# Dense attention with two heads to a step and their values products alternating between the two column halves of TensorE

### What is the reference?

```python
K = (x @ Wk + bk).reshape(N, HEADS, DK)          # 8 heads of 32
Q = (x @ Wq + bq).reshape(N, HEADS, DK)
V = (x @ Wv + bv).reshape(N, HEADS, DV)
att = jnp.exp(jnp.einsum('ehd,ehd->eh', Q[receivers], K[senders]) / sqrt(DK))
denom = jax.ops.segment_sum(att, receivers, num_segments=N)
msg = (att / denom[receivers])[:, :, None] * V[senders]
agg = jnp.zeros((N, HEADS, DV)).at[receivers].add(msg)
out = jax.nn.relu(agg).reshape(N, HEADS * DV)
out = jax.nn.relu(jax.nn.relu(out @ Wa + ba) @ Wf + bf)
return x + out                                   # x is the layer norm of the stage's input
```

### What does the change do?

Heads go in pairs. The loops are written out in full: 40 steps, each a block of 125 senders for two heads.

- **Scores** are issued in three parts: 1024 columns of the first head (two products into banks 3 and 4), the 226 remaining columns of both heads (two products into bank 5), and 1024 columns of the second head (banks 6 and 7). Each part waits for the exponentials of the step before, since there is one set of banks. ScalarE takes three exponentials a step, of 1024, 2 x 226 and 1024 columns.
- **Values**: for each of the three spans a product of the first head (partitions 0 to 63) and one of the second (64 to 127), alternately.
- **Buffers**: six weight buffers (three steps) in place of four. Four lie in `nT`, which the layer norm left there; two are new.
- **Eviction**: one ScalarE instruction of 128 partitions a pair into `raw`, from where SP spreads four pieces into `aggT` and `den` by transfers.
- **Loads**: `qs` and `ks` hold four heads. SP issues the loads of four heads at the block's start, and those of a later pair once the scores two pairs back are done. The first scores of a pair wait for both heads.
- **Values' layout**: `vs` is filled once. VectorE writes the biased values of all heads straight into it, in the projections, and POOL fills in the ones there. POOL's copies go.
- Since `nT` is overwritten, **xT + nT** moves from VectorE in the output layers to one POOL instruction in the counting block.

The diff, cut to its core:

```diff
-        va = sm("va", [B, NB, HV], F32)
+        vs = sm("vs", [B, NB, H, 2 * DH], F32)
...
                 pool_ranges(pool)
+                pool.memset(vs[:, :, :, DH:], 1.0)
...
-                    dve.tensor_tensor(va[:, b, :], c.ps[0:B, 6 + b % 2, 0:HV], c.p("bv", rows=B), ALU.add)\
-                        .then_inc(s_ve, 1)
+                    dve.tensor_tensor(vs[:, b, :, 0:DH], by_head(c.ps[0:B, 6 + b % 2, 0:HV]),
+                                      by_head(c.p("bv", rows=B)), ALU.add).then_inc(s_ve, 1)
...
         with nc.Block() as block:
+            @block.gpsimd
+            def _(pool):
+                pool.tensor_tensor(c.xT[:, :, :], c.xT[:, :, :], c.nT[:, :, :], ALU.add)
...
+        PAIRS, SLOTS, AHEAD = H // 2, 6, 2
+        STEPS = PAIRS * NB
...
+                def spread(pair):
+                    sp.wait_ge(s_raw, pair + 1)
+                    for y in range(2):
+                        head = 2 * pair + y
+                        rows = slice(head % 4 * DH, head % 4 * DH + DH)
+                        for to, r in ((aggT, y * 2 * DH), (den, y * 2 * DH + DH)):
+                            sp.dma_start(to[rows, head // 4, :], raw[r:r + DH, pair % 2, :])\
+                                .then_inc(s_out[pair % 2], 16)
+                for head in range(4):
+                    stack(head)
+                for pair in range(PAIRS):
+                    if pair + 2 < PAIRS:
+                        sp.wait_ge(s_sc, (pair + 1) * NB * 3)
+                        for y in range(2):
+                            stack(2 * pair + 4 + y)
+                    spread(pair)
...
+                def scores(t):
+                    pair, b = t // NB, t % NB
                     if b == 0:
+                        for y in range(2):
+                            head = 2 * pair + y
+                            pe.wait_ge(s_stk[head % 4], 128 * (head // 4 + 1))
+                    for i, part in enumerate(PARTS):
+                        if t:
+                            pe.wait_ge(s_ex, 3 * (t - 1) + i + 1)
...
+                def values(t):
+                    pair, b = t // NB, t % NB
+                    if b == 0 and pair:
+                        pe.wait_ge(s_raw, pair)
+                    pe.wait_ge(s_wt, 2 * t + 2)
                     for a, w in SPANS:
-                        mm = pe.matmul(sums(y, 0, a, w, 2 * DH), vs[:, y % 2, b, :], ex[:, at % EX, a:a + w],
-                                       start=(b == 0), stop=(b == NB - 1), skip_group_check=True)
+                        for y in range(2):
+                            mm = pe.matmul(c.psf[y * 2 * DH:y * 2 * DH + 2 * DH, a:a + w], vs[:, b, 2 * pair + y, :],
+                                           pair_weights(t)[:, y, a:a + w], start=(b == 0), stop=(b == NB - 1),
+                                           skip_group_check=True)
                     mm.then_inc(s_av, 1)
...
+                def take(pair):
+                    act.wait_ge(s_av, (pair + 1) * NB)
+                    if pair >= 2:
+                        act.wait_ge(s_out[pair % 2], 64 * (pair // 2))
+                    act.activation(raw[:, pair % 2, :], c.psf[:, 0:N], ACT.Copy).then_inc(s_raw, 1)
...
-                for k in range(KD):
-                    dve.tensor_tensor(c.xT[:, k, :], c.xT[:, k, :], c.nT[:, k, :], ALU.add).then_inc(s_x, 1)
-                dve.wait_ge(s_x, KD)
```

More of the change, by code:

```diff
@@ L446, in attention, with pair_weights, pair_scores @@
         hot.close()
[L452 to L461, removed]
-        scale = DH ** -0.5
[L464 to L473, removed]
+        PAIRS, SLOTS, AHEAD = H // 2, 6, 2
+        STEPS = PAIRS * NB
+        qs = sm("qs", [P, 4, N], F32R)
+        ks = sm("ks", [P, 4, N], F32R)
+        more = sm("more", [B, SLOTS - KD, N], F32)
+        raw = sm("raw", [P, 2, N], F32)
+        s_sc, s_ex, s_wt, s_av, s_raw = (c.sem("at_" + n) for n in ("sc", "ex", "wt", "av", "raw"))
+        s_stk = [c.sem(f"at_stk{i}") for i in range(4)]
+        s_out = [c.sem(f"at_out{i}") for i in range(2)]
+        scale = DH ** -0.5
+        MAIN = 2 * 512
+        REST = N - MAIN
+        PARTS = ("first", "rests", "second")
+        def pair_weights(t):
+            slot = 2 * t % SLOTS
+            return c.nT[0:B, slot:slot + 2, :] if slot < KD else more[:, :, :]
+        def pair_scores(part):
+            bank = {"first": 3, "rests": 5, "second": 6}[part]
+            return c.ps[0:B, bank, 0:2 * REST] if part == "rests" else c.psf[0:B, bank * 512:bank * 512 + MAIN]
         with nc.Block() as block:
@@ L519, in values @@
[L519 to L525, removed]
+                def scores(t):
+                    pair, b = t // NB, t % NB
+                    if b == 0:
+                        for y in range(2):
[4 more added lines that the diff above has]
+                            pe.wait_ge(s_ex, 3 * (t - 1) + i + 1)
+                        to = pair_scores(part)
+                        if part == "rests":
+                            runs = [(y, MAIN, REST, y * REST) for y in range(2)]
+                        else:
+                            runs = [(i // 2, a, 512, a) for a in range(0, MAIN, 512)]
+                        for y, a, w, at in runs:
+                            head = 2 * pair + y
+                            mm = pe.matmul(to[:, at:at + w], ks[:, head % 4, b * B:b * B + B],
+                                           qs[:, head % 4, a:a + w], start=True, stop=True, skip_group_check=True)
+                        mm.then_inc(s_sc, 1)
@@ L529, in values @@
                     mm.then_inc(s_av, 1)
[L530 to L542, removed]
+                for t in range(AHEAD):
+                    scores(t)
@@ L544, in _ @@
+                for t in range(STEPS):
+                    if t + AHEAD < STEPS:
+                        scores(t + AHEAD)
+                    values(t)
             @block.scalar
             def _(act):
[L546 to L566, removed]
@@ L570, in _ @@
+                take(PAIRS - 1)
             @block.vector
             def _(dve):
[L572 to L575 removed]
+                for t in range(STEPS):
+                    for y in range(2):
+                        dve.wait_ge(s_ex, 3 * t + y + 2)
+                        to = pair_weights(t)[:, y, :]
+                        dve.tensor_tensor(to, to, count[:, t % NB, :], ALU.mult)\
```

54 lines of the change are left out of this document (21 added, 33 removed).

### What did one profiled run look like?

How to read it: one execution, slowest core, us unless ns; L and a number is a source line. 1 busy time by engine, 2 the same in 40 slices (tenths; PEclk the granted TensorE clock), 3 DMA queues, 4 the chain that set the end, 5 groups by cost and what they waited for, 6 DMA issues and landing times. The chain is left out here.

```text
span 2542.7 us, 36977 instructions
## 1 busy us (share of the span) xinstructions
PE 2261.7 (89%) x12779; PEld 1696.9 (67%) x12779; DVE 1381.0 (54%) x1918; ACT 1076.3 (42%) x1527; POOL 565.2 (22%) x531
## 2 busy tenths in 40 slices
PE   6988899977894999999998667999999995799998
PEld 3544343435553999999997653899865553699998
DVE  5488444463322666666664033555531126999997
ACT  1000354522101666666665010677711113776765
POOL 0000000000074222222221722788700002200000
PEclk8999999988796999999999888999999997999999
DMA  2100211101203888888885632788730003000000
GB/s 85 71 0 0 61 41 41 40 25 54 91 2 92 264 283 282 282 283 285 282 282 171 170 109 88 197 204 201 200 117 0 1 0 149 1 1 1 0 0 41
DMA packets 108685, 285.86 MB, mean 112 GB/s; under 512 B 47686, under 2 KB 53813, under 8 KB 98848
## 3 DMA queue, kind: packets, MB, share of 16 engines
q1 hardware_dynamic: 42848, 194.50, 23.2%
q0 software_dynamic: 65728, 89.97, 13.4%
HBM read 240.44 MB, written 43.65 MB: 112 GB/s over the span
## 5 line engine op out<-in xcount | busy, mean ns | idle before, releaser
L1760 PE MATMUL ps<-ft,kw 128*128 128x125 f32 x2880 | 343.1, 279 | 36.4 <-DVE ft L1685 23.3
L1760 PEld LDWEIGHTS ps<-ft,kw 128*128 128x128 f32 x2880 | 331.2, 193 | 50.5 <-DVE ft L1685 29.9
L1070 DVE TENSOR_TENSOR wl<-wexp,wh 128x2048 fp32r<-128x2048 f32 (+1 forms) x128 | 225.1, 1759 | 162.2 <-ACT wh L992 162.2
L944 PE MATMUL ps<-xh,wh 128*128 128x234 f32 x1024 | 287.6, 281 | 2.2 <-DVE xl L1083 2.2
L944 PE MATMUL ps<-xh,wl 128*128 128x234 f32 x1024 | 283.3, 277 | 0.0
L944 PE MATMUL ps<-xl,wh 128*128 128x234 f32 x1024 | 282.9, 276 | 0.0
L1254 POOL DMA_INDIRECT pg<-prows,srcI x170 | 215.4, 1267 | 57.2 <-issue 39.2
L992 ACT ACTIVATE wh<-wexp 128x2048 fp32r<-128x2048 f32 (+1 forms) x128 | 190.9, 1492 | 63.3 <-DVE gates L1063 63.3
L944 PEld LDWEIGHTS ps<-xh,wh 128*128 128x128 f32 x1024 | 197.7, 193 | 2.6 <-DVE xl L1083 2.6
L944 PEld LDWEIGHTS ps<-xh,wl 128*128 128x128 f32 x1024 | 198.3, 194 | 0.0
L944 PEld LDWEIGHTS ps<-xl,wh 128*128 128x128 f32 x1024 | 198.1, 193 | 0.0
(11 more groups left out here) (242 smaller groups left out, 4075.0 us busy)
## 6 DMA issues: line engine op xcount, KB each, us to landing
wexp<-wexp_d SPq DMA_DIRECT2D x64, 1024.0 KB, 7.5
wexp<-wexp_d SPq DMA_DIRECT2D x64, 512.0 KB, 6.5
yrows<-y SPq DMA_DIRECT2D x64, 468.0 KB
attr<-attr_d SPq DMA_DIRECT2D x42, 250.0 KB, 5.5
kw<-kw_d SPq DMA_DIRECT2D x2, 4608.0 KB, 19.6
qs<-qk SPq DMA_DIRECT2D x36, 156.2 KB, 3.8
ks<-qk SPq DMA_DIRECT2D x36, 156.2 KB, 4.1
whh<-whh_d SPq DMA_DIRECT2D x1, 3072.0 KB, 10.2
```

The source lines that it names most:

```text
L944: mm = pe.matmul(c.ps[:, 2 + 2 * s + w, m * CAP:m * CAP + CAP], lhs[:, s, a:a + P], rhs[:, s, k, :], start=(k == 0 and n == 0), stop=(k == ...
L1070: dve.tensor_tensor(wl[:, s, part], wexp[:, s, part], wh[:, s, part].bitcast(F32), ALU.subtract)\
L1760: mm = pe.matmul(out[:, m * B:m * B + B], w[:, k, f, m * P:m * P + P], ft[:, f % RF, a:a + B], start=False, stop=False, skip_group_check=True)
```

### How fast was the old version?

| | |
|---|---|
| median of three runs | 2545.13 us |
| the profiled execution | 2544.39 us |
| its span, first to last instruction | 2542.7 us |
| TensorE, VectorE, ScalarE, POOL busy | 89%, 54%, 42%, 22% |
| projections, counting (approximately) | 42 to 101 us, 101 to 267 us |
| attention, from its first product to the next block | 275.0 to 530.4 us |
| mean granted TensorE clock, share of full speed | 0.950 |

### Faster or slower?

Change in run time: -3.4%.

The changed kernel takes 2456.65 us (median of four runs, 2455.89 to 2457.91), the kernel before 2544.99 on the same chip (four runs, 2540.64 to 2545.24). The ratio is 0.9657, 95% interval 0.9641 to 0.9674. The forecast was 2469 us in a range of 2446 to 2539: sign and mechanism hold, and the time is 12 us lower. The profiled execution took 2455.89 us, with a span of 2454.0.

A forecast was written before the change was run, and what follows sets the result against it. TensorE was taken to bound the attention stage. Start +8.9, loop -91.3, end +4.3 and POOL's addition +2 sum to -76.1 from 2544.39: 2468.3, with the median's 0.74 2469 us; range 2446 to 2539.

The forecast's parts named there:

- The idea: Attention loop: two heads' values products on separate column halves run side by side; TensorE at 4.02 us a step against 6.02.
- The rivals in which the halves take turns: Values one after the other, V = 4.34: 2535 us, chance 0.14; with 0.19 us per turn: 2573 us, chance 0.08.
- V: TensorE's values time in a step of two heads, six products in twelve passes; taken as 2.70 us.
- B1 can begin only with A2: Values: second head's first pass (B1) starts with first head's second (A2), in program order; 2.24 + 0.43 = 2.67 us.
- The rival of full overlap: Values of two heads in V = 2.24, second head not a pass late: 2450 us; counted within the mechanism's 0.75.
- the estimate of 2.73: Values: the skill's 0.79 of the ideal for three column groups, applied to two halves: V = 4.34 / 1.59 = 2.73.
- S: TensorE's scores time in a step of two heads, six products with one change of shape; taken as 1.32 us.
- The start: Attention's start: first scores at 281.0 (+6.0), first values 6.6 us later at 287.6; +8.9 us in all.
- The end: Attention's end: last eviction, four SP transfers and 0.3 take 7.0 us against 2.73 before; +4.3 us.
- POOL's addition: Sum xT + nT on POOL in the counting block, slowing VectorE's selections: +2 us, bounds nothing to about 13 us.
- The terms at nothing: 0 us each: VectorE's four dropped additions, POOL's memset of ones beside the index chain, biased values in 32-element pieces.
- The forecast's narrower range: Whole kernel, for the forecast's own mechanism alone, varying V, S and counting: 2448 to 2486 us.

### Why was the prediction right, and where its steps failed?

*The idea* held: a values product on half of the array leaves the other half free, and TensorE stays the bound, with ScalarE waiting for it, and VectorE for ScalarE, in every step. The rivals in which the halves take turns are out: twelve passes start in six pairs, not 0.43 us apart.

*V, the largest term,* failed in one step: "products begin in program order … B1 can begin only with A2, one pass late". They don't, and V is 2.26 and not 2.70: 40 x 0.44 = 17.6 of the 18.0 us by which the loop was shorter than predicted. The rival of full overlap had the right V. The Trainium skill, "TensorE: Matmul & The Clock Gate", section "Measured speedup vs the span model", has 2.38 times for three column tiles, and the estimate of 2.73 carried its 0.79 of the ideal over to two. Set against the 4.34 estimated for one head after the other, 2.26 is 1.92 times, 0.96 of the ideal, so for two halves the measurement decides against 2.73.

*S* was 1.32 and is 1.34. *The start* was 13.8 and 6.6 us and is 14.2 and 6.5. *The end* was 7.0 and is 6.5. These came from the transfers' landing times and from a step-by-step count of what stands ahead, and they hold.

*POOL's addition* failed: "+2", taken from the earlier trace rows as "Five such pieces", measures 10.7 at SP's first load. Of these 9.3 lie between the counting's first and last product; the other 1.4 come before it, and the counting began anywhere from 102.1 to 104.5 in kernels that are alike up to there. Beside the kernel whose one difference is the addition's place, it is 10.9 of the counting and 11.7 of the time. The price from the row was right for a scaling of 1024 elements, and wrong for one addition of 5000: length and inputs both matter, and the term should have gone near its upper bound of 13. The Trainium skill, "SBUF — State Buffer", section "SBUF: two separate sides", has the loser of the shared port pair block fully for the whole instruction; the trace agrees here (10.71 beside 10.91), and disagrees only for the short scaling (1.10 beside 3.3). "The trace disagrees" was said of the rule on the strength of another kind of instruction.

*The terms at nothing* hold. After the attention VectorE waits 11.23 us for the layers, where it waited 6.00 after 5.57 of additions, and the memset takes 2.31 us beside an index chain whose instructions last as long as before; the wait of TensorE that the earlier trace rows show as 1.8 us is 2.2.

The two failures pull against each other, -18 and +9, and so the time came out closer (12 us) than the larger of them; that is luck. The forecast's narrower range, 2448 to 2486, is also not the sum of the bounds named ahead of it: these add up to -23 and +26, that is 2446 to 2495. The measured time lies in either.

### What carries over to other kernels?

When a product fills only half of TensorE's columns, put a second, independent one on the other half and alternate, each with its own output partitions; keep TensorE fed by enough buffers: in the one run with a pair fewer, the waits cost the clock as well. Before work is moved to POOL, look for a gap of VectorE's own: POOL's instructions of 5000 elements stopped both kinds of VectorE instruction tried here, the f16 selections and the f32 multiplications, for their whole length. A price read from a row holds for that form and size of instruction, not per element.

### What was not expected of the hardware?

Passes on different column halves started 7 to 15 ns apart in the step shown of the changed kernel, although one pass of the other head stood between them in the program. With three between nothing changed (2.26 us for the values); with five, the later one began when three were left (3.16 us).

POOL's scalings of 1024 elements let VectorE in within one instruction, while one of 5000 and every addition tried did not.
